# Softmax attention with the row-maximum products six heads ahead instead of five, and the negated maxima in two copies

**Profile.** How to read it: one execution, slowest core, us unless ns; L and a number is a source line. 1 busy time by engine, 2 the same in 40 slices (tenths; PEclk the granted TensorE clock), 3 DMA queues, 4 the chain that set the end, 5 groups by cost and what they waited for, 6 DMA issues and landing times. The chain is left out here.

```text
span 2603.3 us, 46545 instructions
## 1 busy us (share of the span) xinstructions
PE 2098.8 (81%) x12590; PEld 1609.6 (62%) x12591; DVE 1667.0 (64%) x4422; ACT 1073.6 (41%) x2211; POOL 1004.5 (39%) x1101
## 2 busy tenths in 40 slices
PE   3888878787688888889945777766898989898994
PEld 2565555554556656568944565645776666676994
DVE  5777777777776666764556777776555555554444
ACT  2333333333255555555532323221444444444663
POOL 2222323321345555453542334333434444342444
PEclk8998898889599999999976787875999999999997
DMA  7100000001000000002230000010000000000223
GB/s 254 67 0 0 0 0 0 0 0 45 35 10 10 11 9 10 10 11 68 75 99 14 0 0 0 0 53 35 8 11 7 10 7 10 7 10 21 65 71 124
DMA packets 43039, 76.06 MB, mean 29 GB/s; under 512 B 8950, under 2 KB 32374, under 8 KB 41974
## 3 DMA queue, kind: packets, MB, share of 16 engines
q1 hardware_dynamic: 29500, 52.97, 6.1%
q0 software_dynamic: 9216, 19.94, 2.3%
q10 hardware_dynamic: 4224, 2.10, 0.3%
HBM read 52.96 MB, written 35.00 MB: 34 GB/s over the span
## 5 line engine op out<-in xcount | busy, mean ns | idle before, releaser
L827 DVE CUSTOM_DVE_ANT_0 psum<-psum,causal_q 128x512 f32<-128x512 f32 (+3 forms) x1024 | 474.3, 522 | 301.7 <-PE psum L1033 275.8
L563 ACT ACTIVATE probs<-psum 128x384 f32<-128x384 f32 (+1 forms) x768 | 347.8, 526 | 241.0 <-PE psum L1073 158.9
L447 POOL TENSOR_SCALAR qm<-q,head_mask 16x512 fp32r<-16x512 f32 x256 | 175.3, 695 | 511.0 <-ACT q L542 275.2
L1033 PE MATMUL psum<-k,qm 96*128 96x256 f32 (+2 forms) x1024 | 235.1, 344 | 46.6 <-DVE neg_max L827 31.0
L494 POOL DMA_INDIRECT y_rows<-probs,to_row x160 | 154.5, 966 | 196.3 <-ACT probs L632 168.3
L1033 PEld LDWEIGHTS psum<-k,qm 96*128 96x128 f32 x1024 | 176.7, 194 | 84.2 <-issue 21.9
L1061 PE MATMUL psum<-qm,k 128*128 128x256 f32 (+2 forms) x1024 | 227.7, 344 | 0.0
L438 POOL TENSOR_SCALAR qm<-q,head_mask 96x512 fp32r<-96x512 f32 x256 | 178.7, 701 | 95.6 <-DVE q L795 81.6
L1061 PEld LDWEIGHTS psum<-qm,k 128*128 128x128 f32 x1024 | 174.4, 191 | 29.7 <-issue 15.4
L1090 PE MATMUL psum<-probs,vs 128*32 128x512 f32 (+3 forms) x2048 | 190.8, 446 | 0.0
L1523 ACT ACTIVATE silu<-psum 128x512 f32<-128x512 f32 x136 | 81.2, 597 | 224.4 <-PE psum L165 222.7
(11 more groups left out here) (264 smaller groups left out, 4886.0 us busy)
## 6 DMA issues: line engine op xcount, KB each, us to landing
xs<-sorted SPq DMA_DIRECT2D x84, 144.0 KB
probs<-y_rows SPq DMA_DIRECT2D x32, 256.0 KB, 4.2
wup<-l_wup SPq DMA_DIRECT2D x2, 2048.0 KB, 8.1
wdn<-l_wdn SPq DMA_DIRECT2D x2, 2048.0 KB, 8.0
y_rows<-probs,to_row POOLq DMA_INDIRECT x160, 2.2
stage<-l_wup SPq DMA_DIRECT2D x17, 128.0 KB, 2.3
x_res<-L_attn_x ACTq DMA_DIRECT2D x8, 256.0 KB, 7.2
sorted<-tok,place POOLq DMA_INDIRECT x128, 2.3
```

What stands on the lines that cost most here:

```text
L447: pool.tensor_scalar(qm[96:112, h % QM, :], q4[96:112, gr, :].bitcast(F32), g["head_mask"][96:112, h:h + 1], 1.0, ALU.mult, ALU.mult).then ...
L563: act.activation(probs[:, h % RH, at:at + n], bank[c][:, lo:lo + n], ACT.Exp, scale=float(HD) ** -0.5).then_inc(s["probs"].sem, 1)
L827: dve.tensor_tensor_reduce(src[:, lo:lo + n], src[:, lo:lo + n], g["causal_q"][:, T - n:T], -1.0, 3e38, ALU.add, ALU.min, neg_max[:, i, 96 ...
L1033: last = pe.matmul(out[:, lo:lo + n], qm[0:96, h % QM, i * P:(i + 1) * P], k4[0:96, gr, 0:n], start=lo == 0, stop=True, skip_group_check=True)
```

**Timings so far.**

| | before |
|---|---|
| median of 3 runs | 2608.64 us (2604.13 to 2610.21) |
| the profiled execution | 2605.25 us, span 2603.3 us |
| TensorE matmul busy | 2098.8 us, 81% |
| VectorE busy | 1667.0 us, 64% |
| ScalarE busy | 1073.6 us, 41% |
| GpSimd busy | 1004.5 us, 39% |
| reductions to maxima, line 827, with their reads | 474.3 + 141.6 us |
| products for the maxima, line 1033 | 235.1 us |

**Task.**

```python
def _L1_attn_ref(x, qkv_w, qkv_b, out_w, out_b):
    qkv = (x @ qkv_w + qkv_b).reshape(b, s, 3, h, hd)
    q, k, v = (qkv[:, :, 0], qkv[:, :, 1], qkv[:, :, 2])
    logits = jnp.einsum('bqhd,bkhd->bhqk', q, k)
    causal_mask = jnp.triu(jnp.ones((s, s), bool), 1)
    logits = jnp.where(causal_mask, -jnp.inf, logits) * scale
    att = jax.nn.softmax(logits, axis=-1)
    out = jnp.einsum('bhqk,bkhd->bqhd', att, v).reshape(b, s, d)
    return out @ out_w + out_b
...
    xn = _layernorm(x, axis=-1)
    s = _L1_attn_ref(xn, L1_attn_qkv_w, L1_attn_qkv_b, L1_attn_out_w, L1_attn_out_b)
    g = _silu(_L1_ffn_ref(xn, L1_ffn_Wg, L1_ffn_W1, L1_ffn_W2))
    x = x + s * g
```

**Modification.** The products for the row maxima run six heads ahead of the scores instead of five, and the masking of the queries seven heads ahead instead of six. The transpose of a group's maxima stays in its iteration, so it now stands behind the products of the next group's first head. The negated maxima are kept in two copies, even groups in one and odd groups in the other, and VectorE's wait ahead of a new group is for the transpose of the group before the previous one. The query and key products of the next block's groups 0 and 1 move from iterations 8 and 12 to 7 and 11.

```diff
-AHEAD = 5
-MASK_AHEAD = 6
+AHEAD = 6
+MASK_AHEAD = 7
...
-QK_AT = {8: 0, 12: 1, 15: 2}
+QK_AT = {7: 0, 11: 1, 15: 2}
...
-        neg_max = sb("neg_max", [P, NB, 112], F32)
+        neg_max = sb("neg_max", [P, 2, NB, 112], F32)
...
-                     (neg_max[:, :, :], 0.0), (scan[0][:, 0:16, :], 0.0), (scan[1][:, 0:16, :], 0.0),
+                     (neg_max[:, :, :, :], 0.0), (scan[0][:, 0:16, :], 0.0), (scan[1][:, 0:16, :], 0.0),
...
                 if h % 4 == 0:
 
-                    dve.wait_ge(s["maxT"].sem, s["maxT"].now(k, h // 4))
+                    dve.wait_ge(s["maxT"].sem, s["maxT"].now(k, h // 4 - 1))
...
                         dve.tensor_tensor_reduce(src[:, lo:lo + n], src[:, lo:lo + n],
                                                  g["causal_q"][:, T - n:T], -1.0, 3e38, ALU.add,
-                                                 ALU.min, neg_max[:, i, 96 + h:97 + h])\
+                                                 ALU.min, neg_max[:, h // 4 % 2, i, 96 + h:97 + h])\
...
-                    last = pe.transpose(out[0:112, i * P:(i + 1) * P], neg_max[:, i, :],
+                    last = pe.transpose(out[0:112, i * P:(i + 1) * P], neg_max[:, gr % 2, i, :],
                                         g["ident"][:, :])
```

**Predicted.** TensorE was taken to set the pace in the two softmax layers' attention, idling mostly at the transposes of negated maxima. 2608.6 us - 73 (shorter waits) + 8 (longer starts, new waits) = 2543 us, range 2530 to 2567.

**Outcome.** The kernel now needs 3.0% less time.

| | before | after |
|---|---|---|
| median | 2609.43 us (2604.13 to 2611.47, 4 runs) | 2529.68 us (2526.52 to 2536.09, 4 runs) |
| span of the profiled execution | 2603.3 us | 2527.8 us |
| TensorE matmul busy | 2098.8 us, 81% | 2093.5 us, 83% |
| VectorE busy | 1667.0 us | 1666.0 us |

The ratio is 0.9701 (95% interval 0.9677 to 0.9724): the kernel is faster, by 79.8 us in the medians and by 75.5 us between the two profiled spans. No engine does less work worth naming; what went is TensorE's waiting.

A forecast was written before the change was run, and what follows sets the result against it.

The forecast's parts named there:

- The gain of each transpose: Softmax layers' attention: each transpose of negated maxima could start 1.14 us earlier, over 64 groups 73 us.
- the wait that stays: Transpose of a group's maxima: it would still wait about 0.2 us behind the products with the values.
- The second copy is free, and the masks keep their slack: Negated maxima's second copy costs next to nothing; masked queries stay one head from products, so GpSimd keeps its slack.
- The longer start: Each layer's start: one more head of VectorE-bound products, 2.5 us against 0.8 saved; about 4 us for both layers.
- The new waits: TensorE in attention: removed idle time lets a few waits on query and key splits or banks appear, 4 us.
- the 8 us of allowances: Added time in the sum: about 4 us for the layers' longer starts and 4 us for new waits.
- The strongest way to the other side: Attention: moved query and key products or GpSimd's masks take up the freed time, about 2616 us; chance of slower 0.04.

**Why the prediction was right in its mechanism and too cautious in its sum.**

The change runs the products for the row maxima six heads ahead instead of five. The kernel took 2529.68 us after it against 2609.43 before, ratio 0.9701 (0.9677 to 0.9724). The forecast was 2543 us, 13 us too high; its range was 2530 to 2567, and the median lies 0.3 us under its lower end.

**The main cause.** TensorE transposes the negated maxima of each group of four heads. Before, it did so straight behind the products of the group's last head, and had to wait until VectorE had reduced all four pieces of that head: 45.8 us in 31 waits in layer 1's attention and 43.9 us in 31 in layer 3's. Six heads ahead, the group is complete one head earlier; the products just ahead of the transpose belong to the next group, and only the first of their four reductions must end, since it frees the PSUM bank that the transpose takes. The waits fell to 10.7 and 8.3 us, 70.7 us less. In the two attention stages TensorE's idle time fell by 73.4 us and its busy time by 0.8 us. The proof is the changed kernel with only this wait made long again: it took 2605.44 us, ratio to the kernel before 0.9997 (0.9983 to 1.0011), all of the gain lost.

**The gain of each transpose** was forecast as 1.14 us, the distance from the end of the first reduction to the end of the fourth in one timeline, times 64 groups: 73 us. The measured difference of the waits is 70.7 us over 62 transposes on record, 1.14 us each. This step was right, down to the wait that stays: about 0.2 us was forecast, and the mean is 0.32 us. It could be read off the kernel before because both ends of the shorter wait are already in its timeline.

**The second copy is free, and the masks keep their slack**: this step held. VectorE's busy time is 1667.0 us before and 1666.0 after, GpSimd's 1004.5 and 1003.0, and no wait of TensorE for masked queries is on record in the attention stages after the change.

**The longer start**, one more head of products before the first scores of a layer, was priced at about 4 us for both layers. From the transpose of the first block's tokens to the first scores, layer 1 took 40.3 us before and 41.6 after, layer 3 41.0 and 40.2: in sum 0.5 us. The price was too high. Part of the reason is that the first block's own transpose lies in that stretch and got its shorter wait there (1.10 us before in each layer, none after); the rest stays open.

**The new waits**, for banks and for the split of queries and keys, were priced at another 4 us; this step failed, an allowance with no row behind it. The waits for the split of the keys are 10.0 us in 30 before and after in layer 1. What did appear, and was not foreseen, is a change of place: at the seam of two blocks, where the loops go to the next sequence, VectorE stands still for up to 5 us with no releaser, and TensorE waits 1.1 to 1.8 us for a bank. Before, this happened in layer 3, after, in layer 1. Layer 1 has 7.1 us more of these waits and 4.6 us more of busy time, layer 3 has 8.8 and 5.4 us less, so the sum gains about 2.5 us. It is the main reason why layer 1's attention became only 24.4 us shorter and layer 3's 49.8 us. The clock has little part in the sum: five stretches of some 4 us ran near half rate in the two stages before, and five after. Without the 8 us of allowances the forecast would have been 2536 us. The remaining 6 us to 2529.68 are as much as the interval of the ratio leaves open (0.0024 of 2609 us either way).

**The strongest way to the other side**, as the prediction saw it, was that the moved query and key products or the masks behind them would take up the freed time. They did not. Moving only these products, in the kernel before, gave 2602.66 us, ratio 0.9983 (0.9972 to 0.9995), and putting them back in the changed kernel gave 2529.0 us, no difference that shows. Whether the 0.17% of the first of these is due to their place or to the place of other code isn't settled.

**What the sixth head buys.** Putting the transpose behind the next group's first products while staying five heads ahead also removes the wait for VectorE, but the transpose then stands directly ahead of the scores that use its result. That kernel took 2699.02 us, ratio 1.0345 (1.0319 to 1.0371): the first scores of each group waited 1.81 us for ScalarE's copy and GpSimd's mask, 112.2 us in 62 waits, and behind many of these waits the clock fell to about half for some 4 us. So the order removes one wait, and the extra head keeps the next one from opening.

**What to carry to other kernels.**

When an engine's in-order stream has a step that needs the result of the work just ahead of it, look in the timeline for the row that it would wait for if one more independent piece stood between them; the distance of the two rows, times the count, is the gain, and here it held to within 3 us. Check the consumers at the far side as well: moving a step later by one piece without starting its inputs earlier only exchanges the wait. On a stage where TensorE is the limit, allow for a wait of 1 to 2 us costing more than its length, as the clock behind it may fall; its length alone did not tell here whether it would.

**What the runs showed of the hardware.**

- TensorE's granted clock fell behind some short waits and not behind others of the same length. In the kernel before, 4 us at 1.00 followed a wait of 1.39 us (1002.3 to 1006.3 us) and one of 1.63 us (839.8 to 843.8 us), but behind another wait of 1.63 us the clock was 0.54 (779.5 to 783.2 us). In the changed kernel it was 0.59 over 3.8 us behind a wait of 1.08 us, which had small ones of 0.34 and 0.19 us around it, and in the kernel with the late transpose 0.59 over 4 us behind 2.19 us, close to the lower of the two levels, 1.2 of 2.4 GHz. So in these stages a wait of 1.1 us can be enough, and one of 1.6 us need not be; what decides between them was not tried. In the kernel with the late transpose TensorE's busy time grew by 68.3 us, some 60 of them by the clock (an estimate from the granted clock in slices of 1 us), more than the added idle time of 18.1 us. The Trainium skill, "TensorE: Matmul & The Clock Gate", Part 1, says that the clock gate is set by how busy the engine has been recently, and that it is seen only at a half rate or at the full rate. The trace agrees with the two rates, with 0.89 us for four scores matmuls at the full rate and 1.52 us behind the gap.
- VectorE stood still for 2.97 us (layer 1, after) and 4.96 us (layer 3, before) where its loop starts the next block, though the trace shows nothing that it still waited for: in the second case the products that it reduces next had ended 4.05 us before it began. The stall was in layer 3 in both kernels five heads ahead with the transpose in its old place, and in layer 1 in all three kernels six heads ahead; with the late transpose no such stall is longer than 1.2 us. What places it was not tried and stays open.
